# GpSimd's 1024-column sums and sine products in a self-attention loop, issued as pairs of 512 columns

**Profiler page.** One profiled execution on the slowest core, in us unless ns is written; L12 is line 12 of the kernel. 1 busy time (PEld: TensorE's weight loads), 2 busy tenths in 40 slices (PEclk: granted clock), 3 DMA queues, 4 the chain that ended last, 5 costly groups with the idle time before them and its releaser, 6 DMA issues.

```text
span 387.8 us, 4505 instructions; the slowest of 8 cores (383.0 to 387.8 us)
## 1 busy us (share of the span) xinstructions
PE 344.1 (89%) x1655; PEld 187.7 (48%) x1655; DVE 276.5 (71%) x333; ACT 170.6 (44%) x228; POOL 164.9 (43%) x86
## 2 busy tenths in 40 slices
PE   0889988999989969969979997999898977799996
PEld 0768645434334414323423422333284565687796
DVE  3567585686896994996797798677848689755522
ACT  1345433436435435426344445367521634341642
POOL 1033150395691771590491394470101239943200
PEclk9999996999999999998998999999999999999999
DMA  6942011150321412112101012600192132000001
GB/s 178 261 141 84 27 54 54 40 152 29 95 96 56 152 38 57 55 26 57 55 2 51 11 50 47 199 1 27 38 163 74 40 125 80 3 2 0 0 2 54
DMA packets 17345, 25.91 MB, mean 67 GB/s; under 512 B 4638, under 2 KB 10910, under 8 KB 16940
## 3 DMA queue, kind: packets, MB, share of 16 engines
q1 hardware_dynamic: 17324, 25.64, 22.2%
HBM read 16.40 MB, written 0.58 MB: 44 GB/s over the span
## 4 chain that ended last, share of the span: by engine, by line
PE 63%; DVE 21%; DMA 5%; issue 4%; POOL 3%; ACT 2%; SPq 0%; DVEq 0%; ACTq 0%; POOLq 0%
PE banks L483 12%; PE banks L469 10%; PE banks L438 10%; DVE maxima L1001 5%; PE banks L422 5%; PE banks L453 5%; DVE turned L901 4%; PE banks L467 4%; PE banks L527 3%; DVE wqk_lo L901 3%; PE banks L686 3%; PE banks L696 3%; DMA wo_raw<-in_ca_wo 3%; PE banks L584 2%; DVE o_lo L901 2%
## 5 line engine op out<-in xcount | busy, mean ns | idle before, releaser
L1001 DVE TENSOR_REDUCE maxima<-banks 128x2 f32<-128x1024 f32 x64 | 77.9, 1220 | 46.1 <-PE banks L453 46.1
L1197 POOL TENSOR_TENSOR sums<-sums,probs 128x1024 f32<-128x1024 f32 x35 | 91.0, 2599 | 44.4 <-DVE sums L901 33.7
L779 ACT ACTIVATE probs<-banks 128x1024 f32<-128x1024 f32 x64 | 65.5, 1023 | 68.0 <-PE banks L469 66.6
L483 PE MATMUL banks<-probs,values 128*64 128x512 f32 x256 | 71.7, 640 | 0.2
L469 PE MATMUL banks<-turned 64*128 64x512 f32 x256 | 66.6, 598 | 0.0
L1197 POOL TENSOR_TENSOR z_swap<-z_swap,sin 128x512 f32<-128x512 f32 (+1 forms) x16 | 31.2, 1947 | 66.5 <-DMA z_swap<-z 66.5
L453 PE MATMUL banks<-k_hi,q_hi 64*128 64x512 f32 x128 | 35.3, 553 | 12.1 <-DVE maxima L1001 12.1
L453 PEld LDWEIGHTS banks<-k_hi,q_hi 64*128 64x128 f32 x128 | 11.8, 183 | 50.3 <-DVE maxima L1001 42.9
L483 PEld LDWEIGHTS banks<-probs,values 128*64 128x64 f32 x256 | 12.9, 138 | 45.2 <-issue 37.0
L901 DVE TENSOR_TENSOR turned<-z_swap,z 128x512 f32<-128x512 f32 (+1 forms) x16 | 29.2, 1824 | 0.0
L467 PE MATMUL banks<-neg_max,row_of_ones 64*128 64x512 f32 x128 | 27.9, 431 | 1.2 <-DVE neg_max L901 1.2
(11 more groups left out here) (140 smaller groups left out, 618.5 us busy)
## 6 DMA issues: line engine op xcount, KB each, us to landing
z_swap<-z SPq DMA_DIRECT2D x16, 256.0 KB, 2.3
wqk_raw<-in_w_qk SPq DMA_DIRECT2D x8, 256.0 KB, 2.7
z_swap<-z SPq DMA_DIRECT2D x16, 128.0 KB, 2.4
w_raw<-in_ff_w SPq DMA_DIRECT2D x2, 1024.0 KB, 10.6
cross_z_swap<-cross_z SPq DMA_DIRECT2D x16, 128.0 KB, 2.1
divisor<-inv_d SPq DMA_DIRECT2D x14, 128.0 KB, 3.3
gate_weights<-in_gate_w SPq DMA_DIRECT2D x4, 256.0 KB, 7.1
wv_raw<-in_w_v SPq DMA_DIRECT2D x2, 512.0 KB, 9.7
```

The lines of the kernel that those rows point to most:

```text
L483: mm = nc.tensor.matmul(bank(O_BANK)[HEADS[h]], m.v[:, kt, dims], m.probs[(p * KT + kt) % PROBS][:, h], start=(kt == 0), stop=(kt == KT - 1))
L779: nc.scalar.activation(m.probs[n % PROBS][:].rearrange("p h n -> p (h n)"), banks[:, 2 * (kt % 2):2 * (kt % 2) + 2].rearrange("p h n -> p ...
L1001: nc.vector.tensor_reduce(m.maxima[:, :, qt, half:half + 1], banks[:, scan_banks(p, n):scan_banks(p, n) + 2], AX.X, ALU.max) \
L1197: tensor = lambda out_, a, b, op: nc.gpsimd.tensor_tensor(out_, a, b, op)
```

**Starting point.**

| | before |
|---|---|
| median of 3 runs (lowest to highest) | 388.24 us (387.88 to 400.03) |
| profiled execution: its time / span of its slowest core | 389.59 us / 387.8 us |
| busy: TensorE, VectorE, ScalarE, GpSimd | 344.1, 276.5, 170.6, 164.9 us |
| the chain that ended last, by engine | TensorE 63%, VectorE 21%, DMA 5%, issue 4%, GpSimd 3% |
| GpSimd additions `sums<-sums,probs`, 128 x 1024 | 35, mean 2599 ns |
| GpSimd sine products `z_swap<-z_swap,sin`, 128 x 1024 / 128 x 512 | 8, mean 2557 ns / 8, mean 1337 ns |

**Computes.**

```python
q = _rope(heads(y @ wq), sin, cos)       # y: 1024 x 256, normalised and modulated
k = _rope(heads(y @ wk), sin, cos)       # _rope: x * cos + swapped_pairs(x) * sin
v = heads(y @ wv)
sim = einsum('hnd,hmd->hnm', q, k) * 64 ** -0.5
a = softmax(sim, axis=-1)                # needs row maxima, exp, and sums of the exps
o = einsum('hnm,hmd->hnd', a, v)
x = o.reshape(1024, 1024) @ wo + bo + x
```

**Modification.** Each addition of GpSimd over 128 x 2 x 512 elements becomes two instructions of 512 columns, one for each head, and each sine product of the keys (two segments of 512) becomes one instruction for each segment. The semaphore is raised by the second one. There is no wait between the two. The sine product of the queries was of 512 columns and stays one instruction; VectorE's additions stay as they are.

```diff
@@ sine(p, keys), GpSimd
                 pool.wait_ge(*(s.swap_k if keys else s.swap_q).at(p))
-                part = m.z_sw[:, 1:3] if keys else m.z_sw[:, 0:1]
-                tensor(part, part, m.sin[:, 0:N if keys else HALF].rearrange("p (a n) -> p a n", n=HALF), ALU.mult) \
-                    .then_inc(s.sine.sem, 1)
+                for seg in ((1, 2) if keys else (0,)):
+                    last = tensor(m.z_sw[:, seg], m.z_sw[:, seg], m.sin[:, seg_cols[seg]], ALU.mult)
+                last.then_inc(s.sine.sem, 1)
@@ add(p, kt), GpSimd
                 pool.wait_ge(*s.add.at(p, kt - 1))
-                tensor(total[:], total[:], m.probs[n % PROBS][:], ALU.add).then_inc(s.add.sem, 1)
+                for h in range(2):
+                    last = tensor(total[:, h], total[:, h], m.probs[n % PROBS][:, h], ALU.add)
+                last.then_inc(s.add.sem, 1)
```

**Effect.** The edit saved 5.0% of the run time.

| | before | after |
|---|---|---|
| median (lowest to highest) | 388.63 us (387.88 to 400.03, 4 runs) | 368.60 us (367.62 to 370.37, 4 runs) |
| profiled execution: its time / span of its slowest core | 389.59 us / 387.8 us | 367.62 us / 365.8 us |
| mean granted TensorE clock, by core | 0.977 to 0.982 | 0.999 to 1.000 |
| busy: TensorE, VectorE, ScalarE, GpSimd | 344.1, 276.5, 170.6, 164.9 us | 337.0, 254.9, 169.7, 183.2 us |
| GpSimd's additions, in all | 35 of 1024: 91.0 us | 70 of 512: 104.8 us |

The ratio is 0.9496 (95% interval 0.9446 to 0.9545): 5% or 20 us less; the run of 400.03 us was disturbed and is left out of it. GpSimd has 18 us more to do, VectorE 22 us less, with the same 333 instructions.

What follows compares the result with a forecast made beforehand. TensorE was taken to bound most of the loop, idling 12.1 us for VectorE, which GpSimd delays; 7 us from three iterations plus 2 us from the others, 9 us less, gave 379.0 us, between 371 and 388.

Steps and rivals of the forecast that it cites:

- the mechanism: VectorE operations with both operands in SBUF wait until GpSimd's instruction in progress ends, then get in before its next one.
- the sum: Forecast gain over the whole kernel: 7 us in iterations 2 to 4 plus 2 us for the others, 9 us.
- VectorE gets in between two halves with no wait between them: In the loop, VectorE enters after 512 columns though GpSimd's next instruction is ready; rotation waits 1.03 us instead of 2.0.
- The way to 395.5 us: Opposite case: VectorE stays out between halves, additions 0.17 us longer delay exps and sums, 7.3 us; no separate chance given.
- 1.0 us from the rotation, 0.8 from wqk_lo and 0.5 from o_lo, 2.3 us an iteration: Shorter VectorE waits at the rotation and two subtractions in iterations t = 2, 3, 4; 7 us together.
- VectorE's lateness ends at the scan (the rough score) at which TensorE stands still: Unstated step: gains counted only for VectorE's rotation, o_lo and wqk_lo, against TensorE's 12.1 us idle before the scans.
- 12.1 us of TensorE's idle time is a ceiling: TensorE's idle time before the scans, waiting for VectorE's maxima, was taken as limit on the 9 us gain.
- 2 us for everything outside the three iterations: Allowance of 2 us added for the other iterations, where less idle time was thought available.
- GpSimd's longer work, 7.3 us by the forecast, is hidden: Two halves take 2.54 us instead of 2.37, 0.17 us for each of 43 instructions, hidden as GpSimd is 43% busy.

**Why the prediction was wrong: the mechanism held, the sum was less than half.**

**Main cause.** An operation of VectorE on two operands in SBUF is held until the GpSimd instruction in progress ends; with instructions of half the length it is held half as long or not at all. In each of the three longest iterations of the loop VectorE's chain, from the rotation of the queries over two subtractions (o_lo, wqk_lo) and the cosine product of the keys to the final row maxima, became 4.1 us shorter (12.68 to 8.57), and these iterations 4.6 us on the mean (93.0 to 79.2 us for the three); the other 0.5 us is TensorE's clock, which was 0.71 behind TensorE's wait before and is 1.00 now. With GpSimd's additions and sine products cut to 16 of each 512 columns, VectorE's 512-column subtractions took 0.68 us instead of 1.29 and 1.80 on the mean, and the kernel 365.5 us; the change reached 368.6 from 388.6. The forecast was 379.0 us, a gain of 9 where 20 came.

The Trainium skill's page "SBUF — State Buffer", section "Who interferes with whom", states that a VectorE instruction with two SBUF inputs and a GpSimd instruction that reads SBUF exclude each other, and that the holder keeps the shared ports for its whole instruction. The trace agrees: VectorE's reduction of the maxima, which reads PSUM, took 1220 ns before and 1221 after, while the subtraction o_lo, with both inputs in SBUF, went from 1294 to 794 ns on the mean.

Point by point:

- *VectorE gets in between two halves with no wait between them:* right. The rotation of the queries, forecast to wait 1.03 us instead of 2.0, took 1.72 us instead of 2.68, 0.96 less. The way to 395.5 us, in which VectorE stays locked out, did not come.
- *1.0 us from the rotation, 0.8 from wqk_lo and 0.5 from o_lo, 2.3 us an iteration:* undersized. wqk_lo won 1.06 and o_lo 1.04. The hold of wqk_lo was taken as 1.57 us, from a mean over five iterations; in the three that counted it was 2.15 us (2836 ns on the mean, 683 bare), and half of that is what it won. o_lo went to 0.68 us and is not held at all: the estimate shortened each hold where it stood, but the holds move against each other, and o_lo became free with the sine products split alone, and with the additions split alone.
- *VectorE's lateness ends at the scan (the rough score) at which TensorE stands still:* this step failed; the sum put everything behind that scan at nothing. VectorE still had a cosine product, held 1.03 us by an addition, the last maxima and row_max, which TensorE needs next. Counting it, the four holds give 4.09 us, the 4.1 that the chain lost.
- *12.1 us of TensorE's idle time is a ceiling:* wrong. TensorE's busy time fell too, from 344.1 to 337.0 us. Behind the stalls its products ran at a granted clock of 0.71 on the mean, so it was busy longer there, and this hid the wait for row_max. With the stalls filled by other products and nothing split, the clock was 1.00 in iterations 2 to 4, and they took 91.65 us instead of 93.04: the low clock mostly covered VectorE's lateness there, rather than adding to it.
- *2 us for everything outside the three iterations:* the other large miss. On the slowest cores iterations 0, 1 and 5 gave 5.1 us and the part ahead of the loop 2.3, and iteration 6 took back 0.7: 6.7 us in place of 2. In iteration 0 the clock was the loss itself. Before the change all eight cores waited 3.1 us for row_max ahead of it; over the next 7.1 us the clock was 0.57 to 0.59 on four of them, 0.76 to 0.81 on three and 1.00 on one, and iteration 0 took 28.5, 27.0 to 27.4 and 25.8 us. After the change the wait is 0.93 us, the clock 1.00 and iteration 0 26.8 us on all eight: less than on the seven, and 1.0 us more than on the one. With the additions split alone the wait stayed at 3.08 us and iteration 0 at 28.52 us on the slowest core; with the sine products alone it took 26.49.
- *GpSimd's longer work, 7.3 us by the forecast, is hidden:* mostly right, though the work grew by more. Its additions and sine products took 18.1 us more, and VectorE's last addition waits longer for GpSimd's sums (11.3 us in all, 1.7 before), but an iteration of 26.4 us stands 0.5 us above the 25.9 us with GpSimd's work nearly gone. Iteration 6 is 0.7 us longer than before on the slowest core; no run tested why.

The two parts are not a sum: the sine products alone gave 372.7 us (15.9 less), the additions alone 374.9 (13.7 less), both 368.6 (20.0 less). In the three longest iterations they gave 8.0, 10.4 and 13.9 us; the 4.5 us that they share there are o_lo, three times 1.04, and the 1.4 us of low clock.

That the clock alone made the gain is ruled out. Cores whose mean clock was 1.000 took 379.8 to 383.2 us with nothing split and TensorE's stalls filled, and 363.8 to 366.0 us after the change: some 15 of the 20 us come without any fall of the clock.

**What to carry to other kernels.**

Where a VectorE operation with both operands in SBUF is longer than its own bare length, look for the GpSimd instruction in progress: its length, not GpSimd's busy share, is what VectorE pays, and shorter instructions can win even if GpSimd works longer for it (18 us more here). Follow the late engine's chain to the last thing that others need from it, and don't take the idle time of the waiting engine for a ceiling when its clock falls in the same stretch. Before adding up the holds, ask which ones meet the same instruction: two halves of this change gave 15.9 and 13.7 us alone and 20.0 together.

**What the runs showed of the hardware.**

- A GpSimd instruction is held by VectorE in turn: three additions that stand alone at 2.37 us each took 8.34 us, and six halves, of which two stand alone at 2.50 us, took 10.43 us, with VectorE's operations between them.
- Halving an addition cost GpSimd 0.13 us where no VectorE operation on two operands in SBUF ran beside it (two halves in 2.50 us in the kernel after, a whole one in 2.37 before).
- Behind TensorE's waits of 2.93 us the granted clock was 0.71 over the next 5.8 us; behind waits of 0.36 and 0.93 us it was 1.00. The length of the wait alone does not settle it: behind the same wait of 3.1 us it was anything from 0.57 to 1.00 over the next 7.1 us on the eight cores of one execution.
